# A merged two-row kernel: other orders of its steps on five engines, and another table of PSUM banks

## What was changed

The six strings are replaced. No instruction is added, removed or altered; the order in which the generators are merged changes on TensorE, VectorE, ScalarE, GpSimd and in SyncE's DMA queue, and so does the bank of most tiles. In SyncE's string sixteen 4s matter: one reaches the first `yield`, two move the gate shares, and thirteen load the weights of the second half. Before, these loads stood at positions 20 to 46 (counted from 0) with other transfers between them; after, two stand at 14 and 24, and the other eleven at 30 to 41, with one other step between them. TensorE's string is cut below to its first rows.

```diff
 SP_TURNS = (
-    "1402401004120312302043214421031444444230024441403131032012321123233320201310132013144201031031021011"
-    "0410003111110201001320001132113020000011101")
+    "4402103140011240322301204011024444444444342032031011231320213123330100133330132111000102110120113000"
+    "013322010221023141001110230001144124100010310121")
 PE_TURNS = (
-    "0100000111010010163201100111100020100116301610000221024770172423006041211614300021023415151321404307"
-    "0424754301436125251113106211305054407251023570551113434263255240433504024351731453454422113552150542"
+    "0001000011101010211010011100102000161167016330021210047200174021211034160312642100320470031515244300"
+    "4124751304111142356350212610553041420175235705511104423635523342432051044105347343545411305251235254"
...
```

More of the change, by code:

```diff
@@ L202 @@
 TILE_BANKS = (
[L203 to L207, removed]
@@ L208 @@
-    "0231262301")
+    "6126104564721536074370145423201356701437643524567175016267523604623523710423516470123023674123650674"
+    "0167301245316745023014214072450167352456710201453014567234526745216705231341675023416724523601456701"
+    "4323567016705670456720456074536245352645601046145601520147562467041501637640176467201243675467504261"
+    "2701456210720672014050146017601365720671550231437645713562452724613615016421652450172367204152652375"
+    "2317542370152734267340231670143125016752304651237145017624502351672503452321367452312701424712603530"
@@ L209 @@
+    "2143020123")
 SP_TURNS = (
-    "1402401004120312302043214421031444444230024441403131032012321123233320201310132013144201031031021011"
-    "0410003111110201001320001132113020000011101")
+    "4402103140011240322301204011024444444444342032031011231320213123330100133330132111000102110120113000"
+    "013322010221023141001110230001144124100010310121")
 PE_TURNS = (
-    "0100000111010010163201100111100020100116301610000221024770172423006041211614300021023415151321404307"
-    "0424754301436125251113106211305054407251023570551113434263255240433504024351731453454422113552150542"
@@ L215 @@
[L215 to L219, removed]
@@ L220 @@
-    "0000023210000000032000002343036300002000000010130103150")
-DVE_TURNS = (
[L222 to L228, removed]
@@ L229 @@
-ACT_TURNS = (
[L230 to L236, removed]
+    "0001000011101010211010011100102000161167016330021210047200174021211034160312642100320470031515244300"
@@ new lines @@
+    "4124751304111142356350212610553041420175235705511104423635523342432051044105347343545411305251235254"
+    "5250020230312620523131321233222624341122702232413443274433453546224206353434353553555074534313441715"
+    "1541040104503555552543532112001133123232232030203136733307223225236235433342237522552453454352444534"
+    "5422762556544540555515454444445141110011111111111111110111011111111111011111111111111111111111101111"
+    "1110010100001000111000011111110111011111150101101101101001010011110111011110111000101001020311011100"
@@ new lines @@
+    "0001000011012200000100113000100000000200100015303000000102000020101101010210230201000703001000034002"
+    "201134004001000300103100300302620511000063007000000100100300200")
+DVE_TURNS = (
+    "5444545167040540554646414451007557006005522246646711050424276010124251100385353525772468383117040468"
+    "8883131622640075840101533995977499942926933116550102211106072243345775411232311723230455500222223033"
+    "3441003334341103005154101510004500252221221052200201112012033323103132003353122121111232232324231411"
+    "5253532355343333432433312053411550041540115105004114010511140101400130303323121132323021221302002312"
+    "3320203121302030333233332322221027210164108601890101191121101016091101101140011310111118510011014013"
+    "0111106050118017116114010120100301003171190010011010100171100715011011112105101011122011301042011001"
+    "00035101400100001001003001205920001013180001870100010004001019001100600040021")
@@ new lines @@
+ACT_TURNS = (
+    "4447544554444555545454556444045464407504501505462454314552465570464151450140205664448453265524541952"
+    "1720174505455017763048455867463545355730316199546540427441010263672151554127477122557563446530322033"
+    "5504340443176470811451005044155508007225091651150722912008303118122134331141252959455475543365752436"
+    "3341405511455041050574415450611471809016440910181033010229113023132200090883322133105500360210313141"
+    "1340600020160113112111410030342163110013021310430031111511110722101003321117170311013130002003002250"
+    "3037113342101132233730002133133011390101230104202130110303011302102263313313012022222100302320333622"
+    "223223003182022252237222222232353420321333182320229202230322201303332222212322")
@@ L237 @@
 POOL_TURNS = (
[L238 to L241, removed]
+    "5322324304280452403081385814262518180888345328242202522163040615773323015226323231730341372222203430"
+    "1455242232332334143553313355203323323212533340563234122225434333731502522263233351483054086638218107"
@@ L244, in adaln_block @@
+    "7162312532063262003014644121326306426323531662315113241100027215023162630205011007887226125310026301"
+    "0441320521001103014")
 def adaln_block(nc, x, wq, wk, wv, wout, betas, wqkv, qsc, ksc, wo, lng, lnb, w1, b1, w2, b2, c, wmod,
```

## What the kernel has to compute

```python
h = _layernorm(x, axis=-1) * (1 + ca) + sa
x = x + ga * attn_ref(h, Wq, Wk, Wv, Wout, betas)
h = _layernorm(x, axis=-1) * (1 + cb) + sb
x = x + gb * ffn_ref(h, wqkv, q_scale, k_scale, wo, ln_g, ln_b, w1, b1, w2, b2)

# attn_ref, for each of 8 segments
sq = jax.nn.elu(q) + 1.0
sk = jax.nn.elu(k) + 1.0
z = z + sk.sum(axis=-2, keepdims=True)
scores = jnp.einsum('bhsd,bhtd->bhst', q, k) * scale
att_dot = jnp.einsum('bhst,bhtv->bhsv', jax.nn.softmax(scores, axis=-1), v)
att_mem = jnp.einsum('bhsd,bhdv->bhsv', sq, mem) / jnp.einsum('bhsd,bhdv->bhsv', sq, z)
mem = mem + jnp.einsum('bhsd,bhsv->bhdv', sk, v)
att = gate * att_mem + (1.0 - gate) * att_dot
y = att.reshape(B, SEG, H * DV) @ Wout.T

# ffn_ref, for each of 2 layers
x = x + o @ wo          # o: windowed attention of the shifted, projected x
h = layernorm(shift_token(x)) @ w1 + b1
a, g = jnp.split(h, 2, axis=-1)
x = x + (a * jax.nn.gelu(g, approximate=False)) @ w2 + b2
```

## The kernel as it stood

| | us or share |
|---|---|
| median of 3 runs | 358.53 (357.52 to 388.37) |
| the profiled execution | 359.51, span 357.7 on core 6 |
| spans of the 8 cores | 348.9 to 357.7 |
| PE busy | 322.8 (90%) |
| DVE, ACT, POOL busy | 258.9, 228.3, 156.4 |
| "issue" in the chain that ended last | 5.4% of the span |
| moved by DMA | 25.52 MB, of which 0.84 MB on the instruction queues |

### Profiler output for the unedited kernel

The page is one execution under the profiler, slowest core; times in us unless marked ns, Lnnn a source line. Parts: engine busy times, 40 slices in busy tenths (PEclk is TensorE's granted clock), DMA queues, the critical chain, the costliest instruction groups (busy, mean ns, idle before and its releaser), DMA issues.

```text
span 357.7 us, 13332 instructions; the slowest of 8 cores (348.9 to 357.7 us)
## 1 busy us (share of the span) xinstructions
PE 322.8 (90%) x5486; PEld 239.8 (67%) x5486; DVE 258.9 (72%) x544; ACT 228.3 (64%) x488; POOL 156.4 (44%) x201
## 2 busy tenths in 40 slices
PE   6998996797879989889998989999999999999985
PEld 3587784676668778658565767766546477887754
DVE  4525584535636698998989888678778997797775
ACT  2385786564439617765476859756777779778531
POOL 0002122313048593899884783141059798700000
PEclk9899999999969999999999999999999999999999
DMA  6963539361931444101122111000014011000001
GB/s 160 249 196 68 125 78 278 127 180 42 252 112 36 109 108 122 33 5 61 33 55 50 27 24 33 2 0 2 2 30 93 0 32 47 18 3 3 16 15 29
DMA packets 30715, 25.52 MB, mean 71 GB/s; under 512 B 20672, under 2 KB 24512, under 8 KB 30528
## 3 DMA queue, kind: packets, MB, share of 16 engines
q1 hardware_dynamic: 30656, 24.67, 27.1%
HBM read 15.95 MB, written 4.99 MB: 59 GB/s over the span
## 4 chain that ended last, share of the span: by engine, by line
PE 59%; DVE 9%; issue 5%; ACT 4%; POOL 1%; DVEq 0%; ACTq 0%
PE banks L845 8%; PE banks L944 5%; PE banks L799 4%; PE banks L901 4%; PE banks L887 4%; PE banks L855 4%; PE banks L919 4%; PE banks L875 3%; PE banks L649 3%; ACT rowmem L1527 3%; PE banks L952 2%; PE banks L910 2%; PE banks L739 2%; PE banks L789 1%; PE banks L662 1%
## 5 line engine op out<-in xcount | busy, mean ns | idle before, releaser
L1527 ACT ACTIVATE rowmem<-banks 128x512 f32<-128x512 f32 x194 | 116.3, 636 | 68.7 <-PE banks L845 12.4
L1527 ACT ACTIVATE rowmem<-banks,nb,rs 128x128 f32<-128x128 f32 x128 | 47.3, 471 | 6.2 <-DVE nb L1299 6.2
L845 PE MATMUL banks<-WQKV,rowmem 128*128 128x512 f32 x88 | 44.9, 608 | 1.7 <-DVE rowmem L1309 0.6
L1781 POOL TENSOR_TENSOR rowmem<-rowmem,KEEP 128x512 f32<-128x512 f32 x16 | 20.6, 1298 | 47.4 <-DMA KEEP<-shares_d 29.6
L1527 ACT ACTIVATE rowmem<-rowmem 128x512 f32<-128x512 f32 x60 | 35.7, 626 | 8.1 <-DVE rowmem L1173 6.6
L649 PE MATMUL banks<-rowmem,early 128*64 128x64 f32 x1024 | 34.3, 224 | 2.7 <-issue 1.9
L649 PEld LDWEIGHTS banks<-rowmem,early 128*64 128x64 f32 x1024 | 31.6, 138 | 5.7 <-issue 3.9
L1835 POOL TENSOR_TENSOR rowmem<-rowmem,ROT 128x1024 f32<-128x1024 f32 x16 | 32.0, 2003 | 5.1 <-DVE rowmem L1283 5.1
L1793 POOL TENSOR_TENSOR rowmem<-rowmem 128x512 f32<-128x512 f32 x14 | 18.7, 1338 | 25.6 <-PE banks L758 25.5
L1801 POOL TENSOR_TENSOR rowmem<-rowmem 128x512 f32<-128x512 f32 x14 | 19.7, 1413 | 19.4 <-DVE rowmem L1181 19.3
L944 PE MATMUL banks<-rowmem,W 128*128 128x256 f32 (+1 forms) x96 | 25.2, 388 | 0.3 <-DVE rowmem L1373 0.2
(11 more groups left out here) (136 smaller groups left out, 662.5 us busy)
## 6 DMA issues: line engine op xcount, KB each, us to landing
v_d<-rowmem SPq DMA_DIRECT2D x8, 512.0 KB, 5.0
rowmem<-v_d SPq DMA_DIRECT2D x32, 128.0 KB, 3.5
rowmem<-rowmem SPq DMA_DIRECT2D x28, 130.0 KB, 2.3
rowmem<-gz_d SPq DMA_DIRECT2D x28, 128.0 KB, 4.0
WQKV<-in_wqkv SPq DMA_DIRECT2D x2, 768.0 KB, 7.8
early<-in_wout SPq DMA_DIRECT2D x2, 512.0 KB, 12.4
W<-in_w SPq DMA_DIRECT2D x1, 682.0 KB, 5.7
X<-in_x SPq DMA_DIRECT2D x2, 256.0 KB, 5.1
```

Source lines behind the costliest of these rows:

```text
L845: mm(tile[:, :], RS[b][:, t // 2, t % 2 * P:(t % 2 + 1) * P], WQKV[:, l, w * INNER:(w + 1) * INNER], start=True, stop=True).then_inc(ready ...
L1527: return nc.scalar.activation(o, i, func, **kw)
L1781: g_.tensor_tensor(VG[b][:, m, :, 0:DK], V[b][:, m, :, :], KEEP[:, :, :], ALU.mult).then_inc(s_vg[b], 1)
```

## Measured

Change in run time: +1.1%.

The changed kernel is slower by about 1%: 365.11 us median of 4 runs (361.23 to 372.71) against 358.2 us before, with a ratio of 1.0107 and a 95% interval of 1.0056 to 1.0159. Two of its four executions, and one of the four before (388.37 us), were disturbed and are left out of the ratio; the others took 361.23 and 363.24 us against 357.52 to 358.53, some 4 us more, and not the 6.9 us between the medians.

A forecast was written before the change was run, and what follows sets the result against it. TensorE was taken to bound the kernel, busy 322.8 of 357.7 us. Half of some 8 us of pauses and half clock counted as won: 358.5 - 4 = 354.5 us, range 348 to 361.

The forecast's parts named there:

- The frame: Whole kernel: TensorE, busy 322.8 of 357.7 us, bounds it; only its 35 us idle and stretches of lower clock can change.
- The end of the kernel: Drain at the end, 5.2 us of idle TensorE in 17.7: another merge moves it by a us or so either way.
- The reading of the pauses: Between 80 and 108 us: three waits without visible cause, 5.3 us together; the longest, 2.67 us, read as late instructions behind loads.
- the term for the loads: Loads of the second half's weights, mostly set in one block: half of some 8 us counted as won, 4 us.
- The 8 us: Between 80 and 108 us: 5.3 us of pauses plus another 3 us at half clock, said to hang on weight loads.
- The path to a slower kernel: Block of some 2 MB: gap 2.7 us, clock 3 us, late values some 3 us, giving 367 us; over 2% slower: 0.11.

## Afterwards

### Why the prediction was wrong

Forecast were 354.5 us and a gain of 4 us; the median came to 365.11 us, and the kernel lost some 4 us. The main cause of the outcome is shown: the new orders put more of TensorE's instruction fetches behind bursts of DMA traffic. A late fetch stops TensorE, and after a long stop it runs at 1.2 GHz for some us. TensorE's pauses without a releaser in the first 170 us rose from 7.4 to 13.4 us per core, and, from 36 us on, each one of over 1 us ended 1.2 to 1.8 us after a 16 KB packet of the instruction queue. With the second half's loads, the values and the gates cut to a few columns, the new orders took 349.15 us and the old ones 349.5 us, where the full kernels took 365.11 and 358.2 us.

**The frame held.** It was argued that TensorE bounds the kernel and that only its idle time and its clock are at stake. Its busy time on the slowest core was 322.8 us before and 325.3 us after. The part behind attention's last output projection became 3.0 us shorter on every core (176.7 to 173.6 us in the mean). The end of the kernel moved little, as was said: TensorE idled for 6.0 of the last 19.2 us, against 5.2 of 17.7.

**The reading of the pauses was right.** The longest of three pieces without a releaser in the chain of waits, 2.67 us, was taken as instructions that came late behind the loads. In the changed kernel a pause of 4.70 us at 43.4 us ended only after a 16 KB packet of the instruction queue, which started more than 2 us into the pause, behind a stretch with the DMA engines at 98%. With one load of 768 KB moved from its place shortly before that pause to a later one, the pause at the very same instruction fell from 3.1 to 4.7 us down to 0.3 to 0.9 us on all cores.

**The step that failed is the term for the loads, 4 us of pauses and clock won.** It was half of some 8 us that were said to hang on the loads of the second half, and it was counted as won because most of them now stand in one block. In its place the pauses grew by 6.0 us per core, and the mean span by 4.4 us. The 8 us themselves were too many: with these loads cut to a few columns the old orders took 353.15 us, where the full kernel on the same chip took 358.83 us, 5.7 us more. Two things made the sign wrong. First, only the block was looked at. The first load of projection weights had moved ahead, from 50.9 to 38.6 us after the start, beside a write of values and two reads of gates, and it made a new pause of 3.1 to 4.7 us on all eight cores. The diff showed that move. Second, the loads were taken as the only bursts. Without them the new orders still had 7.7 and 9.6 us of pauses, the old ones 2.9; only with values and gates cut as well did they fall to 3.2 and 0.7. What a merge order decides is what TensorE is doing, and which transfers are under way, when it reaches the end of a block of its instructions. The 201 pauses of over 1 us in all ten traces stand at only 19 places of its stream, counted in matmuls and weight loads. That cannot be read from the length of a block of loads.

**The path to a slower kernel was named, with the wrong place.** A longer fetch pause, a second stretch at half clock and later values were put down as the way to 367 us, and given a small chance since the block was thought to help. The pauses and the clock did come, but on the slowest core only one pause of 2.98 us stands by the block, and pauses of 4.70 and 2.41 us stand ahead of it. Later values are not what TensorE felt: its waits for other engines and DMA before 170 us fell from 10.8 to 7.0 us per core. So the new orders do wait less for data, and lose more by fetches than that wins.

**The terms, as measured.** Bursts cost the new orders 357.7 - 345.9 = 11.8 us of mean span, the old ones 353.3 - 347.1 = 6.2 us; the difference is 5.6 us. Without bursts the new orders are 1.2 us ahead, and 5.6 - 1.2 = 4.4 us is what the mean span lost. Of the 5.6 us, the pauses explain (13.4 - 3.2) - (7.4 - 0.7) = 3.5 us. TensorE's waits for other engines and DMA take 1.5 us off again, as the bursts lowered them by 10.7 - 7.0 = 3.7 us in the new orders and by 13.0 - 10.8 = 2.2 us in the old. The rest, 3.6 us, agrees with the clock: by the mean clocks and spans, time at 1.2 GHz rose by 7.8 us through the bursts in the new orders (0.991 to 0.981) and by 1.3 us in the old (0.990 to 0.988), and 6.5 us more at half clock can cost up to 3.3 us. That share is an estimate, from one execution of each kernel. The cut kernels also compute with constants, and no run parts what that alone does to the clock.

What stays open: the new DMA order alone, under the old compute orders, took 364.91 us against 360.16 us of the kernel before, with only 8.0 us of pauses against 7.4, so the sum of the pauses does not explain this kernel. Its clock of 0.981 is lower, but in part for another reason: behind attention's last output projection four of its cores took up to 1.5 us longer than the other four, which run the same program. The old DMA order under the new compute orders took 370.6 us; its pauses fell to 9.7 us, but TensorE's waits for other engines and DMA rose from 7.0 to 14.6 us, so it does not show what the fetches alone cost.

### What to carry to other kernels

In a long unrolled kernel TensorE's own instructions are a stream of transfers too: where the chain of waits has pieces that nothing releases, look for bursts of DMA at that moment and for an instruction packet shortly before its end. A reordering that fits data waits better can lose by fetches what it wins, so compare the sum of these pauses on all cores before and after, not one place. To judge which it is, cut the bytes of the transfers and leave all orders as they are: here that took two kernels whose mean spans were 4.4 us apart to medians 0.35 us apart.

### What the runs showed of the hardware

- A late instruction fetch stops at the same instruction whatever the traffic: with 19 matmuls of the column sums left, TensorE paused for 3.1 to 4.7 us on the eight cores of the changed kernel and for 0.3 to 0.9 us with one load moved.
- A pause ends at nearly the same distance behind the packet: on the slowest core the packet of the instruction queue started between 45.7 and 45.8 us and took 0.9 us, and TensorE went on at 48.09 us. Over all ten traces that distance was 1.2 to 1.8 us for 201 pauses of over 1 us. With the bursts cut only 9 of these were left in the two kernels, against 35 and 25 in the full ones.
- Bursts, not the compute orders, make much of the difference between cores that run one and the same program. The spans of before lie within 348.9 to 357.7 us; with the bursts cut they lie within 346.0 to 348.1 us (old orders) and 344.5 to 346.9 us (new orders).
- With the bursts cut, the two sets of five orders are 0.35 us of median apart.
